# A recommendation tower on one core: the rounds in which ten weight chunks are split into head and rest

### What is the reference?

```python
# e: (512, 39, 32), w: (32, 741, 32)
p, q = e[:, ROW, :], e[:, COL, :]
z = jnp.einsum('bpc,apc,bpa->bp', p, w, q)
h = jnp.concatenate([z, dense_ctx], axis=1)
h = jnp.maximum(h @ W_top1 + b_top1, 0.0)
h = jnp.maximum(h @ W_top2 + b_top2, 0.0)
y = h @ W_top3
```

### What does the change do?

The round in which a chunk is split and stored was an odd one from round 1 on (4 in round 1, 5 in round 3, and so on to 13 in round 19). It becomes the round of the first use of the chunk before it, less 7: chunks 4 to 13 are split in rounds 2, 6, 9, 13, 16, 20, 24, 28, 32 and 35. ScalarE's heads (a round earlier), VectorE's rests, and SyncE's stores with the load of the next raw chunk but one all follow this table; the spreads keep their rounds.

```diff
-W_CUT_ROUND = {2 * (c - W_CUT_AHEAD) + 1: c for c in range(W_CUT_AHEAD, W_CHUNKS)}
+STORE_ROUNDS = 7
+W_CUT_ROUND = {PASSES[CHUNK_TILES * (c - 1)][0] // QUAD - STORE_ROUNDS: c for c in range(W_CUT_AHEAD, W_CHUNKS)}
```

### What does the profiler show before the change?

How to read it: one execution, slowest core, us unless ns; L and a number is a source line. 1 busy time by engine, 2 the same in 40 slices (tenths; PEclk the granted TensorE clock), 3 DMA queues, 4 the chain that set the end, 5 groups by cost and what they waited for, 6 DMA issues and landing times.

```text
span 205.7 us, 2735 instructions
## 1 busy us (share of the span) xinstructions
PE 180.2 (88%) x861; PEld 89.3 (43%) x861; DVE 156.7 (76%) x181; ACT 79.1 (38%) x135; POOL 108.2 (53%) x112
## 2 busy tenths in 40 slices
PE   0189492997898999979999999999999999999995
PEld 0167252663443544434344444445545443534440
DVE  0479878894798988879989898897989898890200
ACT  2143262153428987145653616071232135001313
POOL 2777778777777777777778777777000000000000
PEclk9999996699999999999999999999999999999999
DMA  5999798657969796999896947194627271800000
GB/s 101 372 390 378 201 267 192 191 145 208 308 167 271 230 254 220 187 288 253 253 225 204 214 94 141 21 209 101 125 70 139 60 144 30 177 0 0 0 0 0
DMA packets 21647, 35.12 MB, mean 171 GB/s; under 512 B 4657, under 2 KB 6897, under 8 KB 21634
## 3 DMA queue, kind: packets, MB, share of 16 engines
q1 hardware_dynamic: 18178, 33.18, 58.7%
q0 software_dynamic: 3456, 1.78, 5.8%
HBM read 27.60 MB, written 7.34 MB: 170 GB/s over the span
## 4 chain that ended last, share of the span: by engine, by line
PE 69%; DVE 14%; issue 7%; ACT 6%; DMA 3%; SPq 1%; DVEq 0%; ACTq 0%
PE u_ps L750 23%; PE z_ps L774 18%; PE hidden_ps L794 7%; PE u_ps L685 6%; DVE product_sb L614 5%; DVE stack_sb L642 4%; PE u_ps L830 3%; DMA factor_sb<-in_short_tables 3%; ACT stack_sb L501 3%; PE turn_ps L712 2%; DVE stack_sb L621 2%; PE hidden_ps L701 2%; DVE stack_sb L631 2%; PE turn_ps L794 2%; PE u_ps L794 2%
## 5 line engine op out<-in xcount | busy, mean ns | idle before, releaser
L387 POOL DMA_INDIRECT rows_sb<-in_tbl,ids_sb x108 | 108.0, 1000 | 36.0 <-issue 32.6
L614 DVE TENSOR_TENSOR product_sb<-u_ps,factor_sb 128x1024 f32<-128x1024 f32 x93 | 110.8, 1220 | 16.7 <-PE u_ps L750 16.1
L750 PE MATMUL u_ps<-stack_sb,w_sb 128*128 128x512 f32 x209 | 74.3, 450 | 4.3 <-DVE product_sb L614 3.7
L750 PEld LDWEIGHTS u_ps<-stack_sb,w_sb 128*128 128x128 f32 x209 | 34.3, 188 | 49.9 <-DVE product_sb L614 35.5
L774 PE MATMUL z_ps<-product_sb,constants_sb 128*32 128x512 f32 x372 | 50.1, 604 | 0.0
L501 ACT ACTIVATE stack_sb<-turn_ps 64x512 fp32r<-64x512 f32 x54 | 32.0, 592 | 25.4 <-PE turn_ps L712 24.9
L685 PE MATMUL u_ps<-stack_sb 128*128 128x512 f32 x56 | 21.1, 516 | 17.0 <-DVE stack_sb L621 16.8
L685 PEld LDWEIGHTS u_ps<-stack_sb 128*128 128x128 f32 x56 | 12.9, 247 | 23.3 <-DVE stack_sb L621 18.3
L642 DVE SCALAR_TENSOR_TENSOR stack_sb<-z_w_sb,codes_sb,u_ps 128x512 fp32r<-128x512 uint8 x28 | 19.5, 742 | 3.0 <-PE u_ps L685 3.0
L794 PE MATMUL hidden_ps<-z_w_sb 128*128 128x256 f32 (+1 forms) x52 | 18.4, 438 | 0.0
L496 ACT ACTIVATE stack_sb<-hidden_ps 128x512 fp32r<-128x512 f32 x12 | 7.2, 596 | 23.4 <-PE hidden_ps L701 23.4
(11 more groups left out here) (34 smaller groups left out, 74.7 us busy)
## 6 DMA issues: line engine op xcount, KB each, us to landing
w_sb<-w_parts SPq DMA_DIRECT2D x56, 256.0 KB, 5.1
w_raw<-in_w_tiles SPq DMA_DIRECT2D x14, 256.0 KB, 6.2
w_parts<-w_head SPq DMA_DIRECT2D x14, 256.0 KB
w_parts<-w_rest SPq DMA_DIRECT2D x14, 256.0 KB
z_w_sb<-in_short_ids SPq DMA_DIRECT2D x6, 512.0 KB, 8.4
rows_sb<-in_tbl,ids_sb POOLq DMA_INDIRECT x108, 4.9
z_w_sb<-in_w SPq DMA_DIRECT2D x1, 1536.0 KB, 8.8
factor_sb<-in_short_tables SPq DMA_DIRECT2D x2, 384.0 KB, 7.8
```

The costliest lines, as they stand in the source:

```text
L387: pool.indirect_dma_start(rows_sb[:, j // QUAD - GATHERED_BLOCK, t, j % QUAD, :], None, tables[j], bass.IndirectOffsetOnAxis(ap=ids_sb[:, ...
L614: dve.tensor_tensor(product_sb[:, k % PRODUCT_SLOTS, :, :], u_ps[:, half:half + 2, :], factor, ALU.mult).then_inc(multiplied, 1)
L750: last = nc.tensor.matmul(u_ps[:, s % 4, :], w_sb[:, c % W_SLOTS, slot, :], stack_sb[:, j, :], start=n == 0, stop=n == len(passes) - 1)
```

### What were the times without the change?

| what | value |
|---|---|
| time, median of 3 runs | 208.31 us (207.38 to 208.49) |
| the profiled execution's own time, and its span | 207.53 us, 205.7 us |
| TensorE matmul, busy | 180.2 us (88%) |
| VectorE, busy | 156.7 us (76%) |
| ScalarE, busy | 79.1 us (38%) |
| product, L614 on VectorE, 93 times | 1220 ns each |
| weight rest, L585 on VectorE, 14 times | 684 ns each |
| weight head, L473 on ScalarE, 14 times | 627 ns each |
| copies that spread a chunk, L435, 56 times | 256 KB, 5.1 us from issue to landing |

### What did the forecast say?

VectorE was taken to bound part of the early rounds, TensorE the rest. 208.3 - 2.0 + 0.3 + 0.8 = 207.4 us, set to 207.3 us as ScalarE's feeding line gets looser; range 205.6 to 209.4 us.

### Did it help?

The edit cost 4.5% of the run time.

The changed kernel is slower: 219.10 us (median of 10 runs, 216.43 to 222.11) against 209.46 us for the kernel before, measured beside it (10 runs, 207.38 to 212.49). The ratio is 1.0447, with an interval of 1.0379 to 1.0516.

The account below looks back on a forecast made before the run.

Parts of the forecast that it names:

- VectorE's cuts bounded the early rounds, and their leaving saves about 2.0 us: Early idle stretches, 50 to 68 and 84 to 100 us: three of five leaving cuts save 0.68 us each, about 2.0 us.
- five late cuts on VectorE cost 0.3 us: Rounds 20 to 35: five more cuts (3.4 us) fit on VectorE, busy 60.78 of 72 us; charge 0.3 us.
- the spread of chunk 3 had about 1.5 us to spare and goes out about 3 us later: SyncE's queue, round 6: chunk 3's spread, with about 1.5 us to spare, goes about 3 us later behind that round's store.
- I charge a stall of 0.8 us in round 9: Start of chunk 3: the later spread stalls the kernel in round 9, adding 0.8 us.
- some congestion is gone: Transfer queue at chunk 3's spread: fewer stores run then, so some congestion goes; no separate size given.
- The strongest way to the other side: Late spreads stop TensorE 1.5 us or more in rounds 6 and 9, late cuts cost 0.3 us each: 209.6 us; slower 0.19.

### Why was the prediction wrong?

**The main cause.** A chunk is 16 weight tiles. Its cut is VectorE's making of the rest of the weights, and its spread is the four copies that bring the stored parts into TensorE's weight buffer. The kernel is 4.5% slower (219.10 us against 209.46 us) because SyncE issues everything in one order, and the new table puts a store of one chunk and a load of another into the same round as, and ahead of, the spread of the weights that TensorE needs next. With only that order swapped, spread ahead of store and load, and every cut left where the change put it, the kernel took 206.62 us (ratio 0.9954). With the distance 6 in place of 7, so that no store shares a round with a spread, it took 206.32 us (0.9888).

**Where the span went.** The profile of the changed kernel is 11.1 us longer than that of the kernel before. Three waits of TensorE for spread weights make 6.1 us (2.35 at chunk 3, 0.80 at chunk 6, 2.95 at chunk 7). Behind the two long ones TensorE runs in part at half clock, 3.1 us. 2.9 us were lost by 58.6 us: the first summing matmuls start at 58.57 us against 55.66 us. Of these, 0.7 us were lost by 50.7 us, ahead of the rounds, and 2.2 us behind that, where the clock was at its lower level for much of the time. About 1.7 us were won from 84 to 100 us, going by the kernel with the spreads put first. That leaves some 0.7 us unnamed.

```profile
54.00:58.00 4.00, 3.54 (x9) 2.29 (x8) 2.39 (x3) 0.46 (x2) 3.08 (x4) 0.53 0.64 215
```

This stretch of the changed kernel (its length, then the busy us of PE, PEld, DVE, ACT and POOL, the granted clock, the DMA share and GB/s; the clock is 0.53) ends before the first spread that is out of place. A second profile of the changed kernel had 0.54 there. The kernel before had 1.00 in its profile, but a kernel that differs from it only in three spreads, all later than this, had 0.67. With the spreads put first it was 1.00, and with the distance 6, which lost nothing, 0.86. So part of this differs from one execution to the next; whether the change adds to it is open. The 4.5% hardly rests on it: six other runs of the changed kernel had a mean clock of 0.960 or 0.961, against 0.945 in the profiled one, so they spent less time at the lower clock, and still took 216.43 to 219.14 us, all above the slowest run of the kernel before beside them (212.49 us).

**That VectorE's cuts bounded the early rounds, and their leaving saves about 2.0 us: right in part.** With the spreads put ahead of the stores, TensorE's idle time from 84 to 100 us is 0.36 us against 2.01 us, and from 50 to 68 us it is not better (2.58 us against 2.23 us). Not all of the 2.01 us was VectorE's. In the kernel before the spread of chunk 4 was issued behind a store and a load, from 81.43 to 82.82 us, and its copies took up to 8.2 us, to 91.06 us. The chain of waits there (start, length, engine, tile, line):

```profile
89.44 1.23 DVE product_sb L614
90.66 0.49 issue
91.15 0.71 PE u_ps L750 x2
```

VectorE was done at 90.66 us, and the first product of chunk 4 came 0.5 us later, when its weights had landed. So 0.5 us of the idle time was already the mechanism that later cost 4.5%. Net of everything, the repaired kernels were 0.5% and 1.1% faster than the kernel before, the second clear of its interval.

**That five late cuts on VectorE cost 0.3 us: too high.** With the spreads put first TensorE is idle 0.06 us from 100 to 188 us, where these cuts run.

**That the spread of chunk 3 had about 1.5 us to spare and goes out about 3 us later: right.** Its last copy landed at 78.00 us in the kernel before, 1.4 us ahead of its product. It went out 3.2 us later, lined up at the same matmuls, than with the spreads put first.

**"I charge a stall of 0.8 us in round 9": the step that failed.** The term for the transfer queue was mis-sized, in three ways.

- The stall itself was 2.35 us. About 3 us of lateness less 1.5 us to spare is 1.5 us; the charge of 0.8 us lies below it because "some congestion is gone". That discount had the wrong sign: the copies took up to 8.0 us to land (8.3 us in the second profile), against 7.0 us in the kernel before. With the wait for the cut kept but the stores and the load behind the spread, they landed within 6.7 us, and TensorE did not wait at this chunk. The Trainium skill, DMA: Bandwidth & Descriptors, section "Queues, rings and completion order", says that descriptors issued by one engine are consumed in ring order on each DMA engine. This pair of kernels agrees: with 512 KB just ahead of the same four copies, 1.3 us more. It is not the whole of it, as the kernel before had a store and a load just ahead too; why these cost 1.0 us more in the changed kernel stays open.
- It was charged once. The same order occurs at chunks 2, 3, 4, 6 and 7, and TensorE waited at three of these, the longest at chunk 7 with 2.95 us. The prediction looked at the transfer for one chunk and at rounds 6 and 9 for its other side; each coincidence of a store round and a spread round needed its own sum.
- It had no term for the clock. With matmuls whose results are overwritten put into the two long waits the clock stayed at 1.00 where it had been 0.69 and 0.64, the weights were as late, and the kernel took 215.38 us, with 1.5 us saved behind each of the two waits in the trace.

The strongest way to the other side, as the prediction gave it, was this very mechanism: waits of 1.5 us in rounds 6 and 9, and 0.3 us for each late cut, at 209.6 us. That figure holds the 0.3 us once; with all five cuts it would be 210.8 us. The mechanism was seen; what it had wrong was the number and length of the waits, and the clock.

**Lateness and traffic together.** The wait for the cut alone, with store and load behind the spread, gave 207.56 us (0.9982), and spreads of chunks 3, 6 and 7 delayed in the kernel before gave 212.87 us (1.0166). So neither explains 4.5% by itself. At chunk 3 the wait for the cut, 2.1 us, used up what there was to spare; 1.0 us of issue and 1.3 us of longer landing on top were paid in full by TensorE. At chunk 7 the wait for the cut alone left TensorE waiting 0.98 us, at full clock, and all of it together 2.95 us, with the clock falling behind it.

### What carries over to other kernels?

When work is moved in a program whose transfers are issued by one engine in one order, write out the new order of that queue, and for each transfer with a reader waiting add up what now stands ahead: the wait for its producer, the issue (0.4 us each here) and the longer landing. Compare the sum with the time to spare at every such place, not only at the first. A transfer that nobody waits for soon belongs behind one that somebody does, and a stall of TensorE of 2 to 3 us is to be priced with the slow matmuls behind it, here half as much again.

### What did the runs show of the hardware?

- Behind waits of TensorE of 2.35, 2.72, 2.95, 2.01 and 1.95 us the granted clock was 0.69, 0.70, 0.64, 0.64 and 0.71 over a stretch of 4 us soon after; behind waits of 1.54 and 0.98 us it was 1.00. Two of these falls were priced, at 1.5 us each.
- Four copies of 256 KB landed within 6.7 and 6.1 us of issue at two chunks, and within 8.0 and 7.1 us when a store of 256 KB and a load of 256 KB went out just before them on the same queue. In the kernel before, with a store and a load just ahead, it was 7.0 us at one chunk and 8.2 us at another.
- The clock of the first rounds can differ where the instructions up to there are the same: from 54 to 58 us it was 1.00 in the kernel before, and 0.67 in a kernel that differs from it only in later spreads.
